# A two-layer conditioned convolution and expert kernel: sums, loads and placements in another order, and one expert tile fewer

**Profile.** How to read it: one execution, slowest core, us unless ns; L and a number is a source line. 1 busy time by engine, 2 the same in 40 slices (tenths; PEclk the granted TensorE clock), 3 DMA queues, 4 the chain that set the end, 5 groups by cost and what they waited for, 6 DMA issues and landing times.

```text
span 1017.0 us, 17518 instructions
## 1 busy us (share of the span) xinstructions
PE 893.1 (88%) x5022; PEld 767.9 (76%) x5023; DVE 464.2 (46%) x1351; ACT 352.4 (35%) x927; POOL 476.7 (47%) x456
## 2 busy tenths in 40 slices
PE   5888789978879899999969999999968965889997
PEld 5888689876657777777757777777758855788996
DVE  6634345443444442332313222333338957577656
ACT  3244345423212233333323333333343312222432
POOL 3614053356577932519699990000018645643431
PEclk9779899977979999999979999999999977889999
DMA  7556798977968655546766733433439888786652
GB/s 167 151 162 156 204 287 260 273 233 242 299 235 250 194 158 168 143 139 181 219 171 197 213 103 103 109 106 112 136 103 257 273 224 239 210 244 168 175 145 79
DMA packets 117730, 190.39 MB, mean 187 GB/s; under 512 B 19761, under 2 KB 59697, under 8 KB 117297
## 3 DMA queue, kind: packets, MB, share of 16 engines
q1 hardware_dynamic: 67408, 80.02, 29.4%
q0 software_dynamic: 24288, 75.81, 25.4%
q10 hardware_dynamic: 25984, 33.96, 9.6%
HBM read 108.92 MB, written 59.83 MB: 166 GB/s over the span
## 4 chain that ended last, share of the span: by engine, by line
PE 57%; DVE 9%; POOL 5%; DMA 4%; issue 3%; ACT 1%; ACTq 1%; SPq 0%; POOLq 0%; DVEq 0%
PE bank L712 46%; PE bank L1221 4%; DVE csum L1799 3%; PE bank L1239 2%; POOL gath L2074 2%; POOL pack L1966 1%; DMA composite<-kernels1a 1%; PE bank L722 1%; PE bank L730 1%; DMA gath<-tile_y,yslot 1%; DMA xrow<-x_rows 1%; PE bank L830 1%; POOL composite L401 1%; DVE A L661 1%; POOL pack L1963 1%
## 5 line engine op out<-in xcount | busy, mean ns | idle before, releaser
L712 PE MATMUL bank<-pack,xT 128*128 (+1 forms) x1344 | 366.5, 413 | 15.0 <-POOL pack L1966 8.6
L712 PEld LDWEIGHTS bank<-pack,xT 128*128 128x128 f32 x1344 | 243.0, 193 | 61.0 <-issue 12.1
L712 PE MATMUL bank<-pack,zT 128*128 (+1 forms) x576 | 153.7, 403 | 18.1 <-DVE zT L1716 18.0
L712 PE MATMUL bank<-xin,composite 128*128 128x256 f32 x960 | 137.4, 307 | 26.9 <-DMA composite<-kernels1a 13.5
L1711 DVE TENSOR_TENSOR xT<-bank,xT 128x512 fp32r<-128x512 f32 x96 | 66.2, 692 | 198.2 <-ACT xT L970 198.1
L712 PEld LDWEIGHTS bank<-xin,composite 128*128 128x128 f32 x960 | 133.2, 219 | 30.0 <-DMA composite<-kernels 15.7
L712 PEld LDWEIGHTS bank<-pack,zT 128*128 128x128 f32 x576 | 106.6, 190 | 50.2 <-DVE zT L1716 17.2
L722 PE MATMUL bank<-A,back_taps 128*128 128x224 f32 (+2 forms) x720 | 111.6, 313 | 25.9 <-DVE A L661 22.5
L722 PEld LDWEIGHTS bank<-A,back_taps 128*128 128x128 f32 x720 | 103.4, 205 | 29.4 <-DVE A L661 25.3
L2016 POOL DMA_INDIRECT sorted_x<-prow,slot x64 | 62.5, 977 | 75.9 <-DVE slot L1554 47.8
L2074 POOL DMA_INDIRECT gath<-tile_y,yslot x64 | 69.9, 1091 | 59.1 <-DVE csum L1799 40.8
(11 more groups left out here) (297 smaller groups left out, 1146.8 us busy)
## 6 DMA issues: line engine op xcount, KB each, us to landing
tin<-sorted_x SPq DMA_DIRECT2D x80, 256.0 KB, 3.1
tile_y<-ty ACTq DMA_DIRECT2D x80, 256.0 KB, 3.5
rawp<-in_packs POOLq DMA_DIRECT2D x53, 256.0 KB, 5.4
rawp<-in_packs POOLq DMA_DIRECT2D x12, 528.0 KB, 7.6
composite<-kernels SPq DMA_DIRECT2D x72, 80.0 KB, 2.4
raw<-in_packs POOLq DMA_DIRECT2D x20, 256.0 KB, 5.7
composite<-kernels ACTq DMA_DIRECT2D x56, 80.0 KB
xrow<-in_x SPq DMA_DIRECT2D x16, 256.0 KB
```

Source lines behind the costliest of these rows:

```text
L712: mm = pe.matmul(dst, lhs(p), rhs(q), start=start and k == 0, stop=stop and k == n - 1)
```

**Timings so far.**

| | us |
|---|---|
| median of 3 runs | 1020.67 (1020.24 to 1026.73) |
| profiled execution | 1018.9 |
| its span | 1017.0 |
| TensorE busy | 893.1 (88%) |
| VectorE busy | 464.2 (46%) |
| ScalarE busy | 352.4 (35%) |
| GpSimd busy | 476.7 (47%) |
| mean granted clock | 0.931 |

**Computes.**

```python
out = x
for i, typ in enumerate(('same', 'upsample', 'same', 'downsample')):     # per sample: kernels scaled by its style
    out = _layer(out, style, weights[i], biases[i], mod_w[i], mod_b[i], typ)
...
# layer 0: 16 experts, the best 4 of each token, and one shared expert
scores = jax.nn.sigmoid(x @ gate_w.T) + bias
topk_w, topk_idx = jax.lax.top_k(scores, TOPK)
g = jnp.einsum('th,eih->eti', x, Wg)
u = jnp.einsum('th,eih->eti', x, Wu)
zw = (jax.nn.silu(g) * u) * cw.T[:, :, None]
out = jnp.einsum('eti,ehi->th', zw, Wd) + jax.nn.silu(x @ Sg.T) * (x @ Su.T) @ Sd.T
...
# layer 1: a dense product, and 8 experts of rank 16, the best 2 of each token
result = jnp.einsum('bnd,od->bno', x, W_base) + b_base
h = jnp.einsum('bnd,erd->bner', x, A)
delta = jnp.einsum('bner,eor->bno', h * route_w[..., None], B)
...
x = x + L0_ffn(L0_cond(x));  x = x + L1_ffn(L1_cond(x))                  # x: 64 x 32 x 512, float32
```

**Change tried.** The table of sums by build step gives each step one group up to group 4, and two in each of the steps 4 to 7, so that thirteen groups are summed in the builds instead of nine; three stay for the loop, one a step. The loads of groups 2 and 3 stand behind sum 8 in the queue of SyncE, those of later even groups ahead of the loop's sum, and the placements of odd groups ahead of the loop's gather in GpSimd's. The plan of the expert tiles is cut into other pieces at other places of the shared tiles. 79 expert tiles are run instead of 80, the last one without a partner.

```diff
@@ -20,7 +20,7 @@
 PACK = HC * (L + NA) + L
 DOWN = HC * GU
 NPACK = 1 + E0 + 1
-TILES = NG * TOP0 + E0
+TILES = NG * TOP0 + E0 - 1
 CAP = NG * P
 SPARE = E0 * CAP
 ROWS = SPARE + E0 * P
@@ -363,9 +363,10 @@
 
         NB = NG // 2
         CREDIT = 2
-        EARLY_SUMS = 9
+        BUILD_SUMS = {-1: (0,), 0: (1,), 1: (2,), 2: (3,), 3: (4,), 4: (5, 6), 5: (7, 8), 6: (9, 10), 7: (11, 12)}
+        EARLY_SUMS = 13
         ENDS = {1: 2, 3: 3, 5: 4}
-        SUMS = {0: (9, 10), 1: (11, 12), 2: (13, 14), 3: (15,)}
+        SUMS = {0: (13,), 1: (14,), 2: (15,)}
 
         PARTS = ((0, 0), (0, 1), (1, 0))
 
@@ -485,6 +486,7 @@
             with sp.Fori(0, TILES // 2 - 1) as i:
                 for u in range(2):
                     load(NG // 2 + i + 1, u, xs, block_of(2 * i + 2 + u))
+            load(NG // 2 + TILES // 2, 0, xs, block_of(TILES - 1))
 
 
             sp.wait_ge(s_pk, 2 * NPACK)
@@ -532,8 +534,9 @@
                     load_x1(g)
                 if g == 0:
                     place_kernel(sp, 1, 0)
-            for g in range(2, 4):
-                load_x1(g)
+                if g == 8:
+                    load_x1(2)
+                    load_x1(3)
             for i in range(NB + 2):
                 if i + 1 < NB:
                     place_kernel(sp, 1, 2 * i + 2)
@@ -543,11 +546,12 @@
                 for u in range(2):
                     if 0 <= 2 * i - 4 + u < NG:
                         store_out(2 * i - 4 + u)
+                if 2 * i + 4 < NG:
+                    load_x1(2 * i + 4)
                 for g in SUMS.get(i, ()):
                     summed(g)
-                for u in range(2):
-                    if 2 * i + 4 + u < NG:
-                        load_x1(2 * i + 4 + u)
+                if 2 * i + 5 < NG:
+                    load_x1(2 * i + 5)
             for u in range(2):
                 sp.wait_ge(s_out[u], 16 * (NB + 1))
 
@@ -1010,10 +1014,10 @@
                 for h in range(n):
                     if h + 1 < n:
                         xt_high(h + 1, 0)
+                    zt_high(h, 0)
                     if h > 0:
                         save(h - 1, 1, ytok, 2 * h - 1)
                         x_tile_of(h, 1)
-                    zt_high(h, 0)
                     silu(h, 1)
                     if h + 1 < n:
                         xt_high(h + 1, 1)
@@ -1043,15 +1047,20 @@
                     rows(h, 1)
                     save(h, 1, dst, 2 * i + 1)
                 h = h0 + n - 1
+                xt_high(h + 1, 0)
                 zt_high(h, 0)
                 silu(h, 1)
                 rows(h, 0)
                 save(h, 0, dst, 2 * n - 2)
                 zt_high(h, 1)
+                silu(h + 1, 0)
+                rows(h, 1)
+                save(h, 1, dst, 2 * n - 1)
+                zt_high(h + 1, 0)
                 act.wait_ge(s_scales, 2)
                 a3_high(act, NB)
-                rows(h, 1)
-                save(h, 1, dst, 2 * n - 1)
+                rows(h + 1, 0)
+                save(h + 1, 0, dst, 2 * n)
 
             shared_tiles()
             tiles(NG // 2, TILES // 2, ys)
@@ -1247,11 +1256,11 @@
                          [(lambda p, j=j: zT[:, u, p, j, :], lambda p, j=j: where(p, DOWN + j * L))
                           for j in range(IC)]).then_inc(s_tdn, 1)
 
-            def tiles(h0, n, package, between=()):
-
-
-
-                def pair(i):
+            def tiles(h0, n, package, between=(), one_more=False):
+
+
+
+                def pair(i, turns=2):
                     h = h0 + i
                     w1 = package(2 * i + 1)
                     turn(h + 1, 0)
@@ -1261,7 +1270,8 @@
                     up(h, 1, w1, 1)
                     down(h, 0, w0)
                     w2 = package(2 * i + 2)
-                    turn(h + 1, 1)
+                    if turns == 2:
+                        turn(h + 1, 1)
                     up(h + 1, 0, w2, 0)
                     turn_z(h, 1)
                     up(h + 1, 0, w2, 1)
@@ -1278,6 +1288,11 @@
                 with pe.Fori(len(between), n - 1) as i:
                     pair(i)
                 h = h0 + n - 1
+                if one_more:
+                    pair(n - 1, turns=1)
+                    turn_z(h + 1, 0)
+                    down(h + 1, 0, package(2 * n))
+                    return
                 w0, w1 = package(2 * n - 2), package(2 * n - 1)
                 up(h, 1, w1, 0)
                 turn_z(h, 0)
@@ -1296,7 +1311,7 @@
                 off = place(number) * SLOT
                 return number * 2 + 2, lambda p, n: flat[:, ds(off + (p * PACK + n), 512)]
 
-            tiles(NG // 2, TILES // 2, chosen)
+            tiles(NG // 2, TILES // 2, chosen, one_more=True)
 
             pe.wait_ge(s_pk, 2 * NPACK)
             W1 = place(NPACK - 1)
@@ -1336,7 +1351,7 @@
                 if k >= 0:
                     for u in range(2):
                         if k == 0:
-                            pe.wait_ge(s_ty, CREDIT + NG + TILES - 1 + u)
+                            pe.wait_ge(s_ty, CREDIT + NG + TILES - u)
                         back0(pe, NG + 2 * k + u)
                 if k > 3:
                     ends_sums(pe, 1, k - 4)
@@ -1629,10 +1644,13 @@
             v = [plan[:, k, :] for k in range(10)]
             n_tiles, starts, t0, t1, inside = v[0], v[1], v[2], v[3], v[4]
 
-            def plan_padding():
+            def plan_counts():
 
                 dve.wait_ge(s_cnt, 1)
                 link(dve.tensor_copy(counts[:, :], bank[3][:, I0:I0 + E0]))
+
+            def plan_padding():
+
                 link(ts(t0, counts[:, :], float(P - 1), None, ADD))
                 link(dve.tensor_copy(plani[:, 0, :], t0))
                 link(ts(plani[:, 1, :], plani[:, 0, :], 7, None, ALU.logical_shift_right))
@@ -1666,9 +1684,11 @@
             t_iota = con[0:1, C_T:C_T + TILES]
             by_tile = [1, TILES, E0]
 
-            def plan_packages():
+            def compare_tiles():
                 link(tt(cmp_t[:, :, :], t_iota.rearrange("p (t a) -> p t a", a=1).broadcast_to(by_tile),
                         starts[0:1, :].rearrange("p (a e) -> p a e", a=1).broadcast_to(by_tile), ALU.is_ge))
+
+            def plan_packages():
                 link(dve.tensor_reduce(tabf[:, 0, :], cmp_t[:, :, :], AX.X, ADD))
 
             def plan_rows():
@@ -1726,7 +1746,7 @@
                 dve.wait_ge(s_xt_in[u], 16 * h + 16)
                 tt(ty[:, u, :], bank[4 + u][:, :], x_tile[u][:, :], ADD).then_inc(s_ty, 1)
 
-            def shared_tiles(between):
+            def shared_tiles(ahead, amid, between):
 
                 n = NG // 2
                 xt_low(0, 0)
@@ -1739,7 +1759,11 @@
                     if h > 0:
                         rows_and_x(h - 1, 1)
                     zt_low(h, 0)
+                    for part in ahead.get(h, ()):
+                        part()
                     gated(h, 1)
+                    for part in amid.get(h, ()):
+                        part()
                     if h + 1 < n:
                         xt_low(h + 1, 1)
                     rows_and_x(h, 0)
@@ -1768,12 +1792,16 @@
                 with dve.Fori(len(between), n - 1) as i:
                     pair(h0 + i)
                 h = h0 + n - 1
+                xt_low(h + 1, 0)
                 zt_low(h, 0)
                 gated(h, 1)
                 zt_low(h, 1)
-
-            shared_tiles({0: (lambda: last_place(3, (I0, I0 + E0)),), 1: (plan_padding,), 2: (plan_starts, plan_packages),
-                          3: (plan_rows, plan_table)})
+                gated(h + 1, 0)
+                zt_low(h + 1, 0)
+
+            shared_tiles({1: (lambda: last_place(3, (I0, I0 + E0)),), 2: (plan_counts,)},
+                         {2: (plan_padding,), 3: (plan_starts, compare_tiles), 4: (plan_rows,)},
+                         {3: (plan_packages,), 4: (plan_table,)})
             tiles(NG // 2, TILES // 2, (plan_results, plan_results_rows))
             a3_low(dve, NB)
 
@@ -1883,8 +1911,8 @@
                         a0_low(dve, 1, 2 * k + u)
                 if k == NB - 1:
                     ends_evict(dve, link, 1, 3)
-                if k >= -1:
-                    combine(k + 1)
+                for g in BUILD_SUMS.get(k, ()):
+                    combine(g)
                 if k in (4, 5):
                     x_low(dve, 1, k - 4)
                 if 3 < k < NB - 1:
@@ -2062,7 +2090,7 @@
             ins.then_inc(s_blank1, 1)
 
             for u in range(2):
-                pool.wait_ge(s_tys[u], 16 * ((NG + TILES) // 2 + 1))
+                pool.wait_ge(s_tys[u], 16 * ((NG + TILES + 1 - u) // 2 + 1))
 
             pool.wait_ge(s_yslot, 1)
 
@@ -2080,14 +2108,14 @@
                 if g == 3:
                     place_kernel(pool, 1, 1)
             for i in range(NB + 1):
+                if 2 * i + 3 < NG:
+                    place_kernel(pool, 1, 2 * i + 3)
                 for g in SUMS.get(i, ()):
                     if g + 2 < NG:
```

(2 more changed lines are left out.)

**After the run.** Change in run time: -1.1%.

| | before | changed |
|---|---|---|
| median, us | 1020.24 (1015.48 to 1026.73, 7 runs) | 1009.29 (1006.1 to 1014.22, 7 runs) |
| span of the profiled execution, us | 1017.0 | 1008.5 |
| mean granted clock | 0.931 | 0.923 |

The ratio is 0.9893, with an interval from 0.9856 to 0.9930: some 11 us less, where 22 were forecast. Run once more among the experiments, the changed kernel took 1007.42 us against 1016.85, 9.4 us less; the ratio on record there is 0.9956 (0.9898 to 1.0013). Two of the six executions behind 1007.42 (1017.06 and 1020.80 us) and one of the thirteen behind 1016.85 (1027.47) are on record as slow ones. So the gain is about 1% and may be less.

A forecast was written before the change was run, and what follows sets the result against it. It took waits for placements and reloads queued behind gathers and sums, some 25 us, to bound the loop; start at 836, 132.4 of steps, 17.7 of tail and 8 of waits end at 994, plus 3.7 makes 998 us, range 987 to 1009.

The forecast's parts named there:

- first turn at 836: Layer 1's loop: with VectorE free at 835, its second step was to start at 836 us instead of 842.
- 132.4 us of steps: Layer 1's loop: undisturbed TensorE time for three steps with ends sums and four without, less 1.5 us for low products.
- tail of 17.7: Stretch behind the last loop step to the kernel's end, counted at 17.7 us.
- The tile: Expert tiles: running one tile fewer, with 24 matmuls a tile, was to save 4.9 us.
- The plan in smaller pieces: Ahead of the expert tiles: was to give back about 4 of 6.5 us in which TensorE stood still from 280 to 300.
- The price of four sums in the builds: Builds: each added sum was to cost VectorE about 3.5 us, perhaps 4 with two gather buffers.
- The loop's waits: Layer 1's loop: some 8 us of waits were to stay, as the first placement still follows a gather.
- The loop's later steps: Layer 1's loop: undisturbed steps were to take TensorE 21.7 us with ends sums and 17.2 without.
- The way to no gain that was named: Two gather buffers pace the sums, each doubled step costs 7 us more, loop waits stay: about 1030 us.
- the forecast's mechanism: Layer 1's loop: some 25 us were waiting; moving sums into the builds and loads and placements earlier were both to gain.

**Why the prediction was only partly right.**

It forecast 998 us, in a range from 987 to 1009, where 1009.29 was measured: faster, but by half of what was forecast.

**The main cause.** Moving sums, loads and placements was worth nothing net, and by the medians perhaps less (see Open). Behind the expert tiles, which end with the last product of z (the gated activations), the kernel took 266.9 us before and 266.9 (in a second profile 269.1) with the change; with only the tile and the plan changed it took 266.6, and 1000.24 us in all, no more than the full change (1009.29 and 1007.42 in two sets of runs). So the gain that is there comes from the expert tile and the plan. Counted from the end of the expert tiles, the four sums added to the builds delayed the loop's first turn by 7.4 us (99.5 against 92.1); from that turn to the last one the loop took 149.0 us instead of 157.1, which gave 8.1 us back.

**Where the sum failed.** The forecast added a first turn at 836, 132.4 us of steps, 8 of waits and a tail of 17.7, some 994 us of span. Measured were 841.09, 16.6 of waits beside the same 132.4, and a tail of 18.4, together 1008.5. So two terms were too small: the price of the four sums, which set the first turn, by 5 us, and the loop's waits by 9.

**The tile.** Forecast: 4.9 us. Between TensorE's wait for a split package (expert weights that GpSimd splits in two) and the last product of z lie 222.3 us before and 216.4 after (527.84 to 750.09, 525.18 to 741.57): 5.9 us, and 5.3 to 6.3 less than before in six more profiles with 79 tiles. Right, and a little better than forecast.

**The plan in smaller pieces.** Forecast: 4 us. The expert tiles began 12.8 us sooner (327.45 against 340.26), but at the package wait 2.7 us were left. In between, from 330 to 380, TensorE fell to 43.90 busy us of 50 at clock 0.88, from 45.43 at 1.00: it stood 2.83 and 3.27 us for VectorE, whose last planning operations ran beside GpSimd's package splits (below). In six more profiles of kernels with the same front the package wait came 3.6 to 13.6 us sooner than before, and the last product of z between 730.31 and 740.22; of the kernel before there is one profile. The head start at the end of the expert tiles, 8.5 us where some 9 were forecast, is therefore near the mark partly by luck.

**The price of four sums in the builds.** This is the step that failed first. It was taken as VectorE's own time, 3.5 us a sum, raised to 4 for the gathers. Counted from the end of the expert tiles, the last sum of the builds was done at 97.7 us instead of 77.6: 5.0 us a sum. With four of the sums cut to 8 of 512 columns, VectorE did 8.4 us less and its last sum came 1 to 2 us sooner; its waits for gathers, up to and with the loop's first sum, grew from 11.2 and 12.6 us (two profiles of the change) to 19.0. The two gather buffers set the pace: a group's gather starts when the group two before has been used, its four DMAs take GpSimd 5 to 6 us to issue, and the last lands 4 to 9 us after. At one sum a step this was hidden behind the 7 us of a step: before, two waits for gathers stood in the builds, 2.59 and 0.79 us. The delay is passed on to TensorE, whose queue has the ends sums (small products with an input, ends_y, ends_u or ends_o, that VectorE prepares) in the last build steps: it waited 3.60, 4.20 and 8.65 us for them in the last three build steps. Only 7.4 of the 20 us reached the loop's first turn, where TensorE's wait fell from 10.72 us to 1.55.

**The loop's waits.** Forecast: 8 us in all behind the first turn. They came to 16.6, and nearly all in the first full step, which took 34.6 us (841.09 to 875.66) where 20.2 had been counted. In it TensorE stood 8.38 us for the placement of group 2, which SyncE could issue only behind the store of the thirteenth sum, and 4.28 for edges, with matmuls at a lower clock behind these waits (5.47 us for an apply that takes 3.86; mean granted clock 0.83 from 841 to 876). The forecast had noted that the placement of an odd group stays behind a gather, and had overlooked that the one of group 2 now stands behind four more sums in SyncE's queue. That is not the cause by itself: with this placement put ahead of the store of sum 11, the wait fell to 4.83 us and the end came only 0.9 and 3.1 us sooner than in the two profiles of the change. The wait for edges is not for the sums alone: the eight small copies that make them took 4.72 us instead of 1.39, beside GpSimd's work (last section), so some 3.3 of the 4.28 us are theirs. They took 4.55 to 4.72 us in every profile with thirteen sums and 1.65 with eleven.

**The loop's later steps.** Nearly right: steps 2 and 3 took 19.6 and 21.7 us, against 26.6 and 23.8 before and 17.2 and 21.7 undisturbed, and from there on both kernels run alike.

**The way to no gain that was named** had the right mechanism, gathers that pace the sums. It priced a doubled step at 7 us and the kernel at 1030. A doubled step cost 5 us, and of the 20 us for four of them 7.4 reached the loop's first turn.

**What the right dose is.** With eleven sums in the builds and the same order in the queues, the stretch behind the expert tiles took 255.7 us and the kernel 995.10, near the forecast's 998. That the forecast is nearly met there is no proof of its prices: the first turn came 10.6 us sooner than with thirteen sums, and the loop behind it took as long. With nine sums and that order the stretch took 268.9 us: the order alone won 8 us up to the turn of the loop's step 3, and that step then took 31.2 us instead of 23.8. So both parts of the forecast's mechanism exist; thirteen sums and nine each cost it elsewhere. Eleven sums with the old order were not run, so how much of the 11 us needs the new order is not known.

**Open.** The change's medians (1009.29, 1007.42) lie above that of tile and plan alone (1000.24), and so do the ratios to the kernel before (0.9893 and 0.9956 against 0.9799, whose interval ends at 0.9850), though the profiles agree behind the expert tiles to 3 us. The three were not run together; the kernel nearest to the change that ran beside tile and plan alone, the one with the placement of group 2 ahead, took 1003.27 us. One profile of each set of launches cannot tell whether the front or the rest makes up the difference, so the moved parts may have cost some us rather than nothing. That the reloads of groups 2 and 3, issued at 811.7 to 814.7, slowed the gather that landed 9.1 us after its issue and was waited for 5.76 us, is possible and was not tried.

**What to carry to other kernels.**

Work moved from a stage that waits into one that seems to have slack must be priced by the slowest part of its chain, here the refill of two gather buffers (5 us a sum), not by the time of the engine that ends it (3.5 us); waits that already stand in the receiving stage, here 2.59 and 0.79 us for gathers, say how near that is. Try half of the move as well: eleven sums shortened the stretch behind the expert tiles by 11 us in a profile (and the median by 5 us against tile and plan alone), where thirteen gained nothing. When a queue's order is changed, list for every transfer what now stands in front of it, also for those that were not moved.

**What the runs showed of the hardware.**

Small operations of VectorE grew several times longer beside GpSimd's work. The timeline of VectorE before has the eight copies of edges in the loop's step 1:

```profile
873.19 1.39 DVE L874 COPY edges_p<-edges 32x12 f32<-32x12 f32 x8
```

The timeline of VectorE after has them at 4.72 us, and TensorE waited 4.28 for them:

```profile
870.88 4.72 DVE L878 COPY edges_p<-edges 32x12 f32<-32x12 f32 x8
```

The timeline of GpSimd after, at the same time:

```profile
867.89 4.64 POOL L402 DMA_DIRECT2D composite<-kernels1a  x8 [13.42 <-PE bank L716]
872.53 2.51 POOL L2085 TENSOR_TENSOR res<-res,bb 128x512 f32<-128x512 f32 x2
```

Single copies took between 0.16 and 1.25 us. The first long one (1.19 us from 871.41) ran while GpSimd, by the record, was still issuing DMAs. With tile and plan alone the same eight copies took 1.39 us, with eleven sums 1.65. The planning operations beside the package splits show it too, in the timelines of VectorE and GpSimd after:

```profile
342.46 4.49 DVE L1715 TENSOR_TENSOR hot_all<-con,topi 128x1024 f32<-128x1024 f32 x1
```

```profile
342.33 3.54 POOL L1994 TENSOR_TENSOR pack<-rawp,pack 128x1552 fp32r<-128x1552 f32 x1
```

This product over 128x1024 took 1.22 us before, and a cast of 128x64 took 3.41 after and 0.20 before. Before had one such operation as well, over 128x16, with 3.27 us where it took 1.10 after. The lengthening went the other way too: GpSimd's subtraction took 4.52 us instead of 3.54 where VectorE's second product over 128x1024 had started 0.08 us ahead of it (355.68 against 355.76). The page "SBUF — State Buffer" of the Trainium skill, section "Who interferes with whom", says that VectorE and GpSimd share a pair of ports: in a mode with two ports VectorE contends with GpSimd, and whoever issues first has the pair for the whole instruction; with two inputs in SBUF it contends with a GpSimd instruction that reads SBUF. These durations agree with that rule, though no run here took one of the two engines away.

Launches of one program differ by some 7 to 10 us: four of the change took 1001.25 to 1008.60 us, twelve of the kernel before beside them 1011.57 to 1021.59. In two profiles of the change 11 us lay ahead of the last product of z.
